# Query evictions on another engine, and two reorderings of TensorE's work, in a fused attention and feed-forward layer

**Trace summary.** How to read it: one execution, slowest core, us unless ns; L and a number is a source line. 1 busy time by engine, 2 the same in 40 slices (tenths; PEclk the granted TensorE clock), 3 DMA queues, 4 the chain that set the end, 5 groups by cost and what they waited for, 6 DMA issues and landing times.

```text
span 736.5 us, 11743 instructions; the slowest of 8 cores (722.0 to 736.5 us)
## 1 busy us (share of the span) xinstructions
PE 596.3 (81%) x3041; PEld 249.5 (34%) x3041; DVE 363.3 (49%) x741; ACT 408.8 (56%) x492; POOL 103.1 (14%) x215
## 2 busy tenths in 40 slices
PE   1566778789796987689989977998989898989856
PEld 0442333334342322234433322333333333333322
DVE  3212345454235768655642366654233654554585
ACT  2032553445354653665777755766777778886042
POOL 6342012223121002001110010000000000000110
PEclk9969899999998998999999999999999999999998
DMA  7999956849777360245630102324630020302002
GB/s 219 329 219 212 246 176 151 199 131 278 193 148 161 110 131 13 38 94 106 124 81 10 23 9 35 88 71 87 107 39 7 9 66 8 95 9 94 30 29 85
DMA packets 36266, 78.45 MB, mean 107 GB/s; under 512 B 12510, under 2 KB 16510, under 8 KB 34798
## 3 DMA queue, kind: packets, MB, share of 16 engines
q0 software_dynamic: 16240, 51.87, 30.8%
q1 hardware_dynamic: 19966, 25.84, 12.4%
HBM read 82.22 MB, written 10.02 MB: 125 GB/s over the span
## 4 chain that ended last, share of the span: by engine, by line
PE 40%; DMA 17%; issue 13%; DVE 13%; ACT 13%; POOL 2%; SPq 1%; DVEq 1%; ACTq 0%; POOLq 0%
PE p_o L708 10%; PE p_f L626 8%; ACT sP L1162 8%; PE p_s L687 6%; DMA wo_s<-wqk 5%; PE p_f L772 4%; PE p_f L726 4%; DMA drec<-srec 3%; DMA dtau<-staub 3%; PE p_f L640 3%; DMA wmb<-wmb 3%; DVE x L1025 2%; DMA x<-x 1%; DVE sam L1046 1%; ACT rows L1175 1%
## 5 line engine op out<-in xcount | busy, mean ns | idle before, releaser
L1162 ACT ACTIVATE sP<-p_s 128x1024 bf16<-128x1024 f32 (+1 forms) x320 | 271.1, 894 | 125.3 <-PE p_s L687 123.6
L708 PE MATMUL p_o<-sP,sV 128*65 128x512 bf16 (+3 forms) x640 | 149.6, 356 | 9.6 <-DVE sP L977 7.5
L977 DVE TENSOR_TENSOR sP<-sP,sE 128x480 bf16<-128x480 bf16 (+2 forms) x152 | 51.7, 360 | 156.4 <-ACT sP L1162 155.7
L687 PE MATMUL p_s<-sQ,sK 64*128 64x512 bf16 (+3 forms) x640 | 94.6, 355 | 19.2 <-ACT sP L1162 17.8
L626 PE MATMUL p_f<-hT,wqk_s 128*128 128x512 bf16 x368 | 92.1, 384 | 8.4 <-DVE sQ L888 4.2
L708 PEld LDWEIGHTS p_o<-sP,sV 128*65 128x65 bf16 x640 | 57.9, 111 | 88.5 <-issue 63.7
L640 PE MATMUL p_f<-wv_s,hT 128*128 128x512 bf16 x240 | 60.8, 393 | 13.4 <-DVE b2r L916 7.0
L772 PE MATMUL p_f<-wf_s,qT 128*128 128x512 bf16 x208 | 53.6, 386 | 6.7 <-DVE x L1025 3.9
L726 PE MATMUL p_f<-wo_s,sQ 128*128 128x512 bf16 x213 | 58.0, 394 | 0.0
L687 PEld LDWEIGHTS p_s<-sQ,sK 64*128 64x128 bf16 x640 | 24.6, 94 | 97.7 <-issue 95.0
L626 PEld LDWEIGHTS p_f<-hT,wqk_s 128*128 128x128 bf16 x368 | 34.9, 99 | 51.6 <-issue 16.4
(11 more groups left out here) (140 smaller groups left out, 607.6 us busy)
## 6 DMA issues: line engine op xcount, KB each, us to landing
wmb<-wmb POOLq DMA_DIRECT2D x32, 512.0 KB, 10.1
wqk_s<-wqk POOLq DMA_DIRECT2D x40, 256.0 KB, 5.2
wma<-wma POOLq DMA_DIRECT2D x8, 1024.0 KB, 22.6
x<-x SPq DMA_DIRECT2D x15, 512.0 KB, 4.6
out<-x SPq DMA_DIRECT2D x15, 512.0 KB, 2.8
sx<-x POOLq DMA_DIRECT2D x10, 512.0 KB, 18.0
srb<-drec SPq DMA_DIRECT2D x31, 128.0 KB
sx_first<-x POOLq DMA_DIRECT2D x6, 512.0 KB, 31.4
```

The costliest lines, as they stand in the source:

```text
L687: m = e.matmul(p_s[s % 2][:, 512 * hb + qoff:512 * (hb + 1)], sK[o:o + 64, kt // 4, d, 128 * (kt % 4):128 * (kt % 4 + 1)], sQ[qc % 2][o:o ...
L708: m = e.matmul(p_o[0:65, 512 * hb + qoff:512 * (hb + 1)], sV[:, kt, 2 * d + hb, :], sP[:, s % 4, hb, qoff:512], start=(kt == 0), stop=(kt ...
L977: e.tensor_mul(sP[:, s % 4, :, lo:lo + width], sP[:, s % 4, :, lo:lo + width], sE[:, 2 * d:2 * d + 2, skip:skip + width]).then_inc(v_p, 1)
L1162: e.activation(sP[:, s % 4, :, qoff:512], p_s[s % 2][:].rearrange("p (h j) -> p h j", h=2)[:, :, qoff:512], AF.Exp, bias=EXPB, scale=F1).t ...
```

**Timings so far.**

| what | value |
|---|---|
| time, median of 3 runs (lowest, highest) | 736.02 us (735.91, 738.75) |
| the profiled execution's own time | 738.3 us |
| its span, slowest core (all cores) | 736.5 us (722.0 to 736.5) |
| TensorE matmul busy | 596.3 us, 81% of the span |
| ScalarE busy | 408.8 us, 56% |
| VectorE busy | 363.3 us, 49% |
| GpSimd busy | 103.1 us, 14% |
| chain that ended last, by engine | TensorE 40%, DMA 17%, issue 13%, VectorE 13%, ScalarE 13% |
| TensorE / VectorE / ScalarE busy, 150 to 200 us | 41.22 / 21.09 / 21.07 of 50 us |
| the same, 300 to 350 us | 43.80 / 31.95 / 28.20 of 50 us |
| the same, 700 to 710 us | 6.46 / 8.53 / 5.69 of 10 us |

**Reference program.**

```python
sa, ca, ga, sb, cb, gb = six parts of silu(c) @ wmod
ga, gb = sign * max(|.|, 0.25) of themselves
h = layernorm(x) * (1 + ca) + sa
q, k, v = h @ Wq.T + bq, h @ Wk.T + bk, h @ Wv.T + bv
sim = q @ k.T + relative_bias (by distance) + causal mask
x = x + ga * ((softmax(sim) @ v) @ Wo.T + bo)
h = layernorm(x) * (1 + cb) + sb
h_q = clip(round(h * 127 / rowmax|h|), -128, 127) / (127 / rowmax|h|)
x = x + gb * (h_q @ ternary_weight.T + bias)
```

**Change tried.** Three edits. ScalarE evicts the queries of quarters 0, 1 and 2, VectorE only those of quarter 3. `C1 5` and `M1 7` stand ahead of the two transposes of row pair 1. In the tail `SD` moves up by one projection, `RB` by one, and the first `OE` by two.

```diff
 def _last_feed_forward(t):
-    return [("O", t, 0), ("O", t, 1), ("SD",), ("O", t + 1, 0), ("RB",), ("O", t + 1, 1), ("O", t + 2, 0),
-            ("OE", t, 0), ("OE", t, 1), ("O", t + 2, 1), ("OE", t + 1, 0), ("OE", t + 1, 1), ("Z2", t), ("H2", t), ("AM", t),
-            ("O", t + 3, 0), ("OE", t + 2, 0), ("OE", t + 2, 1), ("Z2", t + 1), ("QZ", t), ("O", t + 3, 1),
+    return [("O", t, 0), ("SD",), ("O", t, 1), ("RB",), ("O", t + 1, 0), ("OE", t, 0), ("OE", t, 1), ("O", t + 1, 1),
+            ("OE", t + 1, 0), ("OE", t + 1, 1), ("O", t + 2, 0), ("O", t + 2, 1), ("Z2", t), ("H2", t), ("AM", t),
+            ("OE", t + 2, 0), ("OE", t + 2, 1), ("O", t + 3, 0), ("Z2", t + 1), ("QZ", t), ("O", t + 3, 1),
...
-    before += [("L1", 2), ("L1", 3)] + _norms(1) + [("C1", 3), ("M1", 4), ("M1", 5), ("M1", 6)] + _columns(1) + [("C1", 5), ("M1", 7), ("C1", 7)]
+    before += [("L1", 2), ("L1", 3)] + _norms(1) + [("C1", 3), ("M1", 4), ("M1", 5), ("M1", 6), ("C1", 5), ("M1", 7)] + _columns(1) + [("C1", 7)]
...
+        def queries_wait(e, qc, d):
+            if qc < 3:
+                e.wait_ge(a_qs, NTH[("Q", qc, d)])
+            else:
+                e.wait_ge(v_q, NTH[("Q", qc, d)] - 3 * NP)
...
# ScalarE
+            def out_queries(qc, d):
+                e.wait_ge(t_q, NTH[("Q", qc, d)])
+                if d == 0:
+                    e.wait_ge(l_bqc, 16)
+                    if qc == 2:
+                        e.wait_ge(t_o, 8 * (qc - 1))
+                e.activation(sQ[qc % 2][:, d, :], out_of(("Q", qc, d)), AF.Identity, bias=sbqc[:, d:d + 1],
+                             scale=F1).then_inc(a_qs, 1)
...
+                elif item[0] == "out" and item[1][0] == "Q" and item[1][1] < 3:
+                    out_queries(*item[1][1:])
...
# VectorE
-                elif of[0] == "Q":
+                elif of[0] == "Q" and of[1] == 3:
                     out_queries(*of[1:])
```

More of the change, by code:

```diff
@@ L486, in build_nc @@
             sem(n) for n in ("v_set", "a_sil", "a_tau", "v_m1", "v_ht", "v_k", "v_q", "a_v"))
-        a_k = sem("a_k")
+        a_k, a_qs = sem("a_k"), sem("a_qs")
         v_bn1, v_st1, g_r1, a_z1, a_ht = (sem(n) for n in ("v_bn1", "v_st1", "g_r1", "a_z1", "a_ht"))
@@ L525, in out_wait @@
             elif g[0] == "Q":
-                e.wait_ge(v_q, NTH[g])
+                queries_wait(e, *g[1:])
             elif g[0] == "V":
@@ L674, in scores @@
                 if kt == 0:
-                    e.wait_ge(v_q, NTH[("Q", qc, d)])
+                    queries_wait(e, qc, d)
                 if kt % 4 == 0:
@@ L883, in out_queries @@
                 if d == 0:
-                    e.wait_ge(l_bqc, 16)
-                    if qc >= 2:
-                        e.wait_ge(t_o, 8 * (qc - 1))
+                    e.wait_ge(t_o, 8 * (qc - 1))
                 e.tensor_scalar(sQ[qc % 2][:, d, :], out_of(("Q", qc, d)),
```

**After the run.** New time over old: 0.988, so faster.

| what | before | after |
|---|---|---|
| time, median of 7 runs (lowest, highest) | 738.46 us (735.91, 741.24) | 729.51 us (725.74, 737.21) |
| ratio, 95% interval | | 0.988 (0.9842 to 0.9919) |
| the profiled execution's own time | 738.3 us | 729.51 us |
| its span, slowest core (all cores) | 736.5 us (722.0 to 736.5) | 727.4 us (714.6 to 727.4) |
| mean span of the eight cores | 730.4 us | 721.9 us |

The kernel became faster by 1.2% (738.46 x 0.012 = 8.9 us). The two last rows split the change of the mean span, 8.5 us: 5.1 us in the tail and 3.4 us ahead of it.

A forecast was written before the change was run, and what follows sets the result against it. Limits differed by stretch: a weight block's DMA in the head, TensorE's waits for query evictions, VectorE's chain released by TensorE in the tail. 736.0 - 3.7 (tail) - 2.0 (queries) = 730.3 us, 8 times in 10 between 725.5 and 736.

The forecast's parts named there:

- The query term: Query evictions: of 12.4 us TensorE waiting most goes over to ScalarE; a sixth, 2 us, goes away with VectorE's queue.
- The forecast's reading: Tail: first ending product follows three projections instead of five, inverses still arrive in time, VectorE's chain moves about 3.7 us.
- lost to other weight transfers: First quarter: the rest of the query evictions' waiting stays or is lost to other weight transfers waited for there; unsized.
- The head: Earlier modulation columns: ScalarE's saving is lost while TensorE waits for a weight block before 74.75 us; counted 0.
- The feared way to a slower kernel: Half of 24 moved evictions hold up exponentials TensorE waits for: 8.3 us more, 740.6 us; chance of slower 0.10.

**Why the prediction was right, and where its sizes were off.**

The forecast was 730.3 us from 736.0, 5.7 us less: 3.7 us in the tail, 2 us by the query evictions, nothing by the earlier modulation columns. Measured were 8.9 us less, 729.51 from 738.46 us (ratio 0.988, 0.9842 to 0.9919). The direction and the mechanisms held. The query term was too small, and a gain through TensorE's clock was not in the sum. That 729.51 lies so near 730.3 is in part luck, because the kernel before ran at 738.46 us in these runs, 2.4 us above the time from which the forecast started.

The main cause is the tail's new order. A kernel with that order alone came to 0.9926 (0.9887 to 0.9964) of the time before, some 5.5 us less. Its tail, from the first projection of the last four row tiles to the end, took 51.7 to 51.9 us on seven of eight cores, as in the full change, against 55.7 to 57.2 us before. The forecast's reading was that TensorE's list releases the first residual addition, that the ending product now follows three projections instead of five (2 x 1.93 us), and that the inverses arrive in time, so about 3.7 us. Measured: the addition starts 7.61 us behind the tail's first projection in place of 11.48, 3.87 us earlier, and the inverses arrive with 0.2 us to spare. Two kernels show that the list and the inverses count together. With only the sums and inverses moved up, the addition stayed at 11.48 us and the ratio was 1.0015. With only the ending products moved up, TensorE waited 1.72 us for the inverses and the addition came at 9.5 us.

That the tail is the larger part rests on the traces: of the 8.5 us by which the mean span of the cores fell, 5.1 us lie in the tail and 3.4 us ahead of it. The times do not settle it. The kernel with the query evictions alone came to 0.9897, but with an interval of 0.9828 to 0.9965, which holds the tail's ratio too; with those of the first two quarters alone it came to 0.9942 (0.9908 to 0.9976).

The forecast left out of the tail what the clock does. On the slowest cores the two groups of products of the third of the last row tiles took 2.91 + 2.59 us in place of 3.57 + 3.09 us, at a granted clock of 0.79 in place of 0.59 of full speed, and the tail became 5.1 us shorter in the mean, 1.2 us more than the earlier addition explains. These 1.2 us are not shown to be the order's. With the old order and the query evictions on ScalarE all eight cores took 55.2 to 55.7 us for the tail in place of some 57, their second group at 1.89 to 2.06 us; 55.5 - 51.8 = 3.7 us is then what the order adds. One core with the new order alone kept the slow groups and took 53.3 us. Why the clock fell at this point on some cores and not on others stays open.

The query term was mis-sized: a sixth of 12.4 us of waiting, 2 us, was to go away. In fact half of the waiting went (12.1 us in the mean of the cores before, 6.0 after), because VectorE had more ahead of a query than the multiplications the forecast named: the evictions of the weighted sums, 1.39 us for two, and the inverses. Three of these waits lie between the transposes of two row pairs, near 100 and 143 us. That stage took 43.3 us before and 39.6 us with the query edit alone, about 1.4 us of it, on most cores, by a clock that no longer fell after the longest wait.

That part of the gain would be lost to other weight transfers, as the forecast said, is seen as well. In the full change four of the eight cores then waited 2.1 to 3.4 us for modulation weights near 125 us, where none had waited before; on two of them TensorE's clock fell behind these waits (granted 0.50 from 129 to 133 us on core 3), and the stage took 44.3 us. On the other four it took 39.1 us, in the mean of all eight 40.9. So 2.4 us of a possible 4.2 remain there, close to the 2 us of the forecast, and the tail begins 3.4 us earlier in the mean.

The head was forecast at nothing, because TensorE waits for a weight block near 74 us anyway. The earlier modulation columns alone gave 1.0001 (0.996 to 1.0042).

The feared way to a slower kernel, evictions that hold up ScalarE's exponentials, did not come about: TensorE's waits for exponentials ahead of the scores were 17.6 us before and 17.8 us after, in the mean of the cores.

How the 3.4 us ahead of the tail divide between the query edit and the spread of weight transfers from run to run is open. With the tail's order alone, queries as before, the tail began at 668.3 us in the mean of the cores, earlier than the 670.1 us of the full change; so that spread is as large as the gain itself.

**What to carry to other kernels.**

In an epilogue with a fixed order, look for the instruction that the longest remaining chain waits for, and see whether its engine is late by its inputs or by its own list; if by the list, move it up until its inputs are what it waits for, and move those up as well. When an eviction stalls the matmul engine, count everything that stands ahead of it in its engine's order, not only its own duration; a move to an engine with less ahead of it can halve the wait although the instruction itself takes nearly as long (0.69 us in place of 0.75 us here). Then look for the next transfer behind the wait: what arrived just in time before can be late after.

**What the runs showed of the hardware.**

TensorE's clock changed along with both edits that helped, though not on every core. After a wait of 2.77 us for a query in the first quarter the next eight matmuls took 3.1 to 3.44 us on six cores of the kernel before and 1.89 us on the two others; after 1.33 us at the same place they took 1.89 us on all eight cores, with the full change and with the query evictions alone. In the tail, eight matmuls of one shape took anything from 1.89 us, at a granted clock of 1.00, to 3.57 us, at 0.50.

An eviction of 128x512 from PSUM with a bias took 0.688 us on ScalarE and 0.751 us on VectorE (medians). The Trainium skill (Trainium Architecture — The Big Picture, the table of the five engines) advises against simple arithmetic on ScalarE, with VectorE up to about three times as fast per element; for this eviction from PSUM the trace has ScalarE as the faster of the two. The Trainium skill's cycle table (VectorE: DVE Perf Modes, the section on the TRN2 errata) gives 172 cycles plus one per element at 1.2 GHz for ScalarE and 120 plus one at 0.96 GHz for VectorE from PSUM, where no faster mode applies, from which an estimate for 512 elements is 0.57 and 0.66 us. The order agrees with the trace; both durations are longer there.
